# A two-layer graph kernel: W loaded by head, score products merged and put first, row words broadcast by transposes, the last h copied later

## The edit

W comes in four loads, one for each head, behind the loads of the attention vectors; TensorE waits for one head at a time. The score product of a tile stands ahead of its h product; its matmuls of x's high part with the high and the low part of the small matrix are one matmul of 16 columns, so there are 8 score matmuls in a tile where there were 12, and DVE adds the two groups of 8 columns with a reduction. The scale is no longer applied in that copy but later, in the operations on the maximum and the shifted scores. The broadcast of the row words is written as transposes. The last tile's h is copied after the words are made, and the mean's product goes to bank 1 and its copy behind those of R.

```diff
-            sp.dma_start(W_raw[:, :, 0:C - FH], W_rows[:, :, FH:C]).then_inc(s_w0, HALVES)
-            sp.dma_start(W_raw[:, :, C - FH:C], W_rows[:, :, 0:FH]).then_inc(s_w0, HALVES)
             for k, a in enumerate((a_self, a_neighs)):
                 sp.dma_start(a_raw[k * H:(k + 1) * H, :], a.rearrange("a h f -> (a h) f")).then_inc(s_av, HALVES)
+            for h in range(H):
+                hh = (h + 1) % H
+                sp.dma_start(W_raw[:, :, h * FH:(h + 1) * FH], W_rows[:, :, hh * FH:(hh + 1) * FH]) \
+                  .then_inc(s_w0[h], HALVES)
...
-            act.wait_ge(s_hm, 1)
-            nc.scalar.activation(hmean[:, FH:C], ps[:, 2, 0:C - FH], ACT.Copy, scale=1.0 / (XS * WS))
-            nc.scalar.activation(hmean[:, 0:FH], ps[:, 2, C - FH:C], ACT.Copy, scale=1.0 / (XS * WS)).then_inc(s_hmc, 1)
-
...
-            for n in range(AHEAD):
+            for n in range(2):
                 kh_high(0, kh_order(n))
             for b in range(NRB):
                 act.wait_ge(s_rb, b + 1)
                 n = min(C, CW - b * C)
                 nc.scalar.activation(R[:, 0, b * C:b * C + n], ps[:, 4 + b, 0:n], ACT.Copy).then_inc(s_rbc, 1)
+            for n in range(2, AHEAD):
+                kh_high(0, kh_order(n))
+            act.wait_ge(s_rt, 1)
+            nc.scalar.activation(r_T, ps[0:H * NT, 0, 0:P], ACT.Copy).then_inc(s_rtc, 1)
+            act.wait_ge(s_hm, 1)
+            nc.scalar.activation(hmean[:, FH:C], ps[:, 1, 0:C - FH], ACT.Copy, scale=1.0 / (XS * WS))
+            nc.scalar.activation(hmean[:, 0:FH], ps[:, 1, C - FH:C], ACT.Copy, scale=1.0 / (XS * WS)).then_inc(s_hmc, 1)
...
+            def copy_scores(i, s):
+                L = i + s * Q
+                dve.wait_ge(s_sc, i * 2 + s + 1)
+                nc.vector.tensor_reduce(sn[:, :, L:L + 1].rearrange("p h a -> p (h a)"),
+                                        ps[:, 4 + s, 0:4 * H].rearrange("p (a n) -> p n a", a=2), AX_X, ALU.add)                   .then_inc(s_sn, 1)
...
-                nc.vector.tensor_scalar(sn[:, :, ds(L, 1)].rearrange("p h a -> p (h a)"), ps[:, 4 + s, 0:2 * H],
-                                        1.0 / (XS * WS), None, ALU.mult).then_inc(s_hev, 1)
...
-            copy_h(Q - 1, 1)
-
-            dve.wait_ge(s_hev, NT)
+            copy_scores(Q - 1, 1)
+
+            S_SCALE = 1.0 / (XS * WS)
+            dve.wait_ge(s_sn, NT)
             nc.vector.tensor_reduce(top[:, 0:H], sn[:, H:2 * H, :], AX_X, ALU.max).then_inc(s_top, 1)
             dve.wait_ge(s_topa, 1)
+            nc.vector.tensor_scalar(topa[:, 0:H], topa[:, 0:H], S_SCALE, None, ALU.mult).then_inc(s_tops, 1)
+            dve.wait_ge(s_tops, 1)
...
             nc.vector.tensor_scalar(words_lo, flat_rest, VS, None, ALU.mult).then_inc(s_low, 1)
+            copy_h(Q - 1, 1)
...
-                for k in range(KT):
-                    x_hi, x_lo = (hT16_a[:, s, part, k * P:(k + 1) * P] for part in range(2))
-                    split_product(ps[:, 2 + s, :], x_hi, x_lo, W16[:, 0, k, :], W16[:, 1, k, :], k)
-                    ins = split_product(ps[:, 4 + s, 0:2 * H], x_hi, x_lo, wa16[:, 0, k, :], wa16[:, 1, k, :], k)
+                parts = [[hT16_a[:, s, part, k * P:(k + 1) * P] for part in range(2)] for k in range(KT)]
+                for k, (x_hi, x_lo) in enumerate(parts):
+                    nc.tensor.matmul(ps[:, 4 + s, 0:4 * H], x_hi, wa16[:, k, :, :].rearrange("p a n -> p (a n)"),
+                                     start=(k == 0), stop=False, skip_group_check=True)
+                    ins = nc.tensor.matmul(ps[:, 4 + s, 0:2 * H], x_lo, wa16[:, k, 0, :], start=False,
+                                           stop=(k == KT - 1), skip_group_check=True)
+                ins.then_inc(s_sc, 1)
+                for k, (x_hi, x_lo) in enumerate(parts):
+                    ins = split_product(ps[:, 2 + s, :], x_hi, x_lo, W16[:, 0, k, :], W16[:, 1, k, :], k)
                 ins.then_inc(s_mm, 1)
...
-            pe.wait_ge(s_w0, 2 * HALVES)
             for h in range(H):
+                pe.wait_ge(s_w0[h], HALVES)
                 for k in range(KT):
                     ins = nc.tensor.transpose(ps[:, 4 + h, k * P:(k + 1) * P], W_raw[:, k, h * FH:(h + 1) * FH],
                                               ident[:, :])
...
-                ins = nc.tensor.matmul(ps[:, 4 + m // KT, m % KT * P:(m % KT + 1) * P],
-                                       words[:, 0, 0, m:m + 1].to_broadcast([P, P]), ident[:, :], start=True, stop=True)
+                ins = nc.tensor.transpose(ps[:, 4 + m // KT, m % KT * P:(m % KT + 1) * P],
+                                          words[:, 0, 0, m:m + 1].to_broadcast([P, P]), ident[:, :])
...
             pe.wait_ge(s_ones, 1)
-            pe.wait_ge(s_hmc, 1)
             pe.wait_ge(s_rbc, NRB)
-            pe.wait_ge(s_rtc, 1)
+            pe.wait_ge(s_hev, NT)
```

More of the change, by code:

```diff
@@ L152, in gnn_two_layers @@
         r_T = aux[0:H * NT, NP // 4:NP // 4 + P]
-        hsum16 = view(work, 3 * CW, 2, KT, P, dt=F16)
+        hsum16 = view(work, KT * C, 2, KT, P, dt=F16)
         adj8_a = view(work, 4 * CW - NP // 4, NP, dt=U8)
@@ L208, in gnn_two_layers @@
         aT = sb("aT", [P, 2 * H], F32)
-        wa16 = sb("wa16", [P, 2, KT, 2 * H], F16)
+        wa16 = sb("wa16", [P, KT, 2, 2 * H], F16)
         ident = sb("ident", [P, P], F32)
@@ L280, in gnn_two_layers @@
         s_adj = [sem(f"adj_half{s}_loaded") for s in range(2)]
-        s_w0 = sem("w0_loaded")
+        s_w0 = [sem(f"w0_head{h}_loaded") for h in range(H)]
         s_av = sem("a_loaded")
@@ L306, in gnn_two_layers @@
         s_lo = sem("hT_low_done")
+        s_sc = sem("scores_product_done")
         s_mm = sem("h_product_done")
         s_hev = sem("h_copied")
+        s_sn = sem("scores_copied")
+        s_tops = sem("tops_scaled")
         s_g = sem("adj_half_transposed")
@@ L689, in _ @@
             relu(0, 0, 0, x_src, a_used)
-            act.wait_ge(s_w0, 2 * HALVES)
+            for h in range(H):
+                act.wait_ge(s_w0[h], HALVES)
             nc.scalar.activation(W16[:, 0, :, :], W_raw, ACT.Copy, scale=WS).then_inc(s_wh, 1)
@@ L749, in w_high @@
                                          scale=WS).then_inc(s_wtc[0], 1)
-            act.wait_ge(s_rt, 1)
-            nc.scalar.activation(r_T, ps[0:H * NT, 1, 0:P], ACT.Copy).then_inc(s_rtc, 1)
             for r in range(2):
@@ L851, in hT_low @@
                                                op0=ALU.mult, op1=ALU.subtract).then_inc(s_lo, 1)
+            def copy_scores(i, s):
[3 more added lines that the diff above has]
+                                        ps[:, 4 + s, 0:4 * H].rearrange("p (a n) -> p n a", a=2), AX_X, ALU.add)                   .then_inc(s_sn, 1)
             def copy_h(i, s):
+                L = i + s * Q
                 dve.wait_ge(s_mm, i * 2 + s + 1)
-                L = i + s * Q
                 nc.vector.tensor_scalar(tile_of(slots[:, 1:H + 1], L), by_head(ps[:, 2 + s, :]), 1.0 / (XS * WS), None,
-                                        ALU.mult)
-                nc.vector.tensor_scalar(sn[:, :, ds(L, 1)].rearrange("p h a -> p (h a)"), ps[:, 4 + s, 0:2 * H],
-                                        1.0 / (XS * WS), None, ALU.mult).then_inc(s_hev, 1)
+                                        ALU.mult).then_inc(s_hev, 1)
             def x_stats_src(i, s):
@@ L872, in stage_a @@
                 if not first:
+                    copy_scores(*prv(i, s))
                     copy_h(*prv(i, s))
@@ L889, in _ @@
             wa = ps[:, 3, 0:KT * 2 * H].rearrange("p (k n) -> p k n", k=KT)
-            nc.vector.tensor_scalar(wa16[:, 0, :, :], wa, WS, None, ALU.mult).then_inc(s_wl16, 1)
+            nc.vector.tensor_scalar(wa16[:, :, 0, :], wa, WS, None, ALU.mult).then_inc(s_wl16, 1)
             dve.wait_ge(s_wl16, 2)
-            nc.vector.scalar_tensor_tensor(out=wa16[:, 1, :, :], in0=wa, scalar=WS, in1=wa16[:, 0, :, :],
+            nc.vector.scalar_tensor_tensor(out=wa16[:, :, 1, :], in0=wa, scalar=WS, in1=wa16[:, :, 0, :],
                                            op0=ALU.mult, op1=ALU.subtract).then_inc(s_wl16, 2)
@@ L899, in _ @@
             copy_half(Q - 1, 1, 0, 0, s_g, s_gev)
-            copy_h(Q - 1, 1)
-            dve.wait_ge(s_hev, NT)
+            copy_scores(Q - 1, 1)
+            S_SCALE = 1.0 / (XS * WS)
+            dve.wait_ge(s_sn, NT)
             nc.vector.tensor_reduce(top[:, 0:H], sn[:, H:2 * H, :], AX_X, ALU.max).then_inc(s_top, 1)
             dve.wait_ge(s_topa, 1)
+            nc.vector.tensor_scalar(topa[:, 0:H], topa[:, 0:H], S_SCALE, None, ALU.mult).then_inc(s_tops, 1)
+            dve.wait_ge(s_tops, 1)
             tops = topa[:, 0:H].unsqueeze(2).to_broadcast([P, H, NT])
-            nc.vector.scalar_tensor_tensor(out=shifted[:, 0, :, :], in0=sn[:, 0:H, :], scalar=-1.0, in1=tops,
+            nc.vector.scalar_tensor_tensor(out=shifted[:, 0, :, :], in0=sn[:, 0:H, :], scalar=-S_SCALE, in1=tops,
```

(30 more changed lines are left out.)

## The computation

```python
def _L0_gnn_ref(x, adj, M, W, a_self, a_neighs):   # M is adj; x is relu(layernorm(x))
    h = (x @ W).reshape(-1, H, OUT_F)
    attn_s = jnp.sum(h * a_self, axis=-1)
    attn_n = jnp.sum(h * a_neighs, axis=-1)
    scores = attn_s.T[:, :, None] + attn_n.T[:, None, :]
    scores = scores * M[None, :, :]
    scores = jnp.where(scores >= 0, scores, ALPHA * scores)
    scores = jnp.where(adj[None, :, :] > 0, scores, NEG_INF)
    attention = jax.nn.softmax(scores, axis=-1)
    return jnp.einsum('hij,jhf->ihf', attention, h).reshape(-1, H * OUT_F)
```

## The kernel as it stood

| | before |
|---|---|
| time, median of 3 runs | 1074.14 us (1073.34 to 1074.67) |
| the profiled execution's own time | 1075.88 us |
| its span | 1074.1 us |
| TensorE matmuls busy | 1043.8 us (97%) |
| DVE busy | 715.1 us (67%) |
| ScalarE busy | 251.1 us (23%) |
| chain that ended last | PE 89%, DMA 3%, DVE 3%, ACT 2% |
| mean granted TensorE clock | 0.994 of full speed |

### Profiler output for the unedited kernel

The page is one execution under the profiler, slowest core; times in us unless marked ns, Lnnn a source line. Parts: engine busy times, 40 slices in busy tenths (PEclk is TensorE's granted clock), DMA queues, the critical chain, the costliest instruction groups (busy, mean ns, idle before and its releaser), DMA issues.

```text
span 1074.1 us, 26149 instructions
## 1 busy us (share of the span) xinstructions
PE 1043.8 (97%) x11386; PEld 758.8 (71%) x11386; DVE 715.1 (67%) x963; ACT 251.1 (23%) x509; POOL 106.8 (10%) x97
## 2 busy tenths in 40 slices
PE   6999899999999999999999989999999999999998
PEld 5655699999999999999999945554444444444443
DVE  5777599999898999899998878888412212112112
ACT  5888643651023010401010133333200000000000
POOL 2333000010000000000000034444200000000000
PEclk9999999999999999999999989999999999999999
DMA  6888464472010000000000032222111111111111
GB/s 227 295 289 281 167 215 163 158 218 99 2 34 3 2 34 2 34 2 34 2 31 2 2 99 99 90 96 78 54 64 40 56 43 40 59 40 42 57 40 39
DMA packets 30445, 89.52 MB, mean 83 GB/s; under 512 B 3233, under 2 KB 5393, under 8 KB 30348
## 3 DMA queue, kind: packets, MB, share of 16 engines
q1 hardware_dynamic: 26603, 81.23, 22.7%
q10 hardware_dynamic: 3744, 6.82, 1.7%
HBM read 74.36 MB, written 13.68 MB: 82 GB/s over the span
## 4 chain that ended last, share of the span: by engine, by line
PE 89%; DMA 3%; DVE 3%; ACT 2%; issue 1%; SPq 0%; ACTq 0%; POOL 0%; DVEq 0%
PE ps L1364 27%; PE ps L1272 14%; PE ps L1270 14%; PE ps L1273 13%; PE ps L1182 5%; PE ps L1183 5%; PE ps L1184 5%; DMA slots<-in_adj_dram 3%; DVE work L935 2%; PE ps L1162 2%; PE ps L1169 1%; ACT slots L731 1%; ACT work L663 1%; DMA work<-in_L_gnn_a_neighs_dram 1%; PE ps L1221 0%
## 5 line engine op out<-in xcount | busy, mean ns | idle before, releaser
L935 DVE SCALAR_TENSOR_TENSOR work<-work,words,adjT 128x1664 f32<-128x1664 f32 x208 | 405.8, 1953 | 32.4 <-PE ps L1273 29.1
L1364 PE MATMUL ps<-slots,adjT 128*128 128x512 f16 x1352 | 294.6, 379 | 0.0
L1364 PEld LDWEIGHTS ps<-slots,adjT 128*128 128x128 fp8e4 x1352 | 130.0, 96 | 164.5
L1270 PE MATMUL ps<-work 128*128 128x129 f16 x1352 | 236.3, 220 | 5.9 <-DVE work L935 5.3
L1270 PE MATMUL ps<-slots,work 128*128 128x129 f16 x1352 | 235.2, 219 | 4.2 <-DVE work L935 3.4
L1272 PE MATMUL ps<-work 128*128 128x129 f16 x1352 | 236.3, 223 | 0.0
L1273 PE MATMUL ps<-work 128*128 128x129 f16 x1352 | 236.3, 219 | 0.0
L1272 PE MATMUL ps<-slots,work 128*128 128x129 f16 x1352 | 235.2, 223 | 0.0
L1273 PE MATMUL ps<-slots,work 128*128 128x129 f16 x1352 | 235.0, 218 | 0.0
L1140 DVE SCALAR_TENSOR_TENSOR work<-ps,rcnt,work 128x512 f32<-128x512 f32 x26 | 19.5, 751 | 232.2 <-PE ps L1364 232.2
L1270 PEld LDWEIGHTS ps<-work 128*128 128x128 bf16 x1352 | 132.4, 98 | 7.8 <-issue 3.4
(11 more groups left out here) (139 smaller groups left out, 1108.0 us busy)
## 6 DMA issues: line engine op xcount, KB each, us to landing
slots<-in_adj_dram SPq DMA_DIRECT2D x25, 767.5 KB, 5.2
slots<-in_adj_dram SPq DMA_DIRECT2D x15, 896.0 KB, 4.7
aux<-in_adj_dram SPq DMA_DIRECT2D x10, 896.0 KB, 4.6
z_rows<-work ACTq DMA_DIRECT2D x26, 256.0 KB, 2.0
work<-z_rows SPq DMA_DIRECT2D x26, 256.0 KB, 2.7
aux<-in_x_dram SPq DMA_DIRECT2D x25, 256.0 KB, 3.8
work<-in_x_dram SPq DMA_DIRECT2D x25, 256.0 KB, 2.6
out_dram<-work SPq DMA_DIRECT2D x25, 256.0 KB, 2.1
```

The source lines that it names most:

```text
L935: nc.vector.scalar_tensor_tensor(out=Pt[:, s, :], in0=R[:, r % 2, :], scalar=words[:, 1, h, i + s * Q:i + s * Q + 1], in1=adjT[:, i, c * C ...
L1270: nc.tensor.matmul(acc(r, m), p_hi, high, start=(fst and m % TPB == 0), stop=False, skip_group_check=True)
L1364: ins = nc.tensor.matmul(ps[:, s, :], edges, y16[:, 0:H, j // 2 + j % 2 * Q, part, :], start=(j == 0 and part == 0), stop=(j == NT - 1 and ...
```

## Measured

New time over old: 0.9944, so faster.

| | before | after |
|---|---|---|
| time, median of 6 runs | 1074.08 us (1073.34 to 1078.21) | 1069.36 us (1068.21 to 1070.27) |
| ratio, 95% interval | | 0.9944 (0.9927 to 0.9961) |
| the profiled execution's own time | 1075.88 us | 1069.49 us |
| its span | 1074.1 us | 1067.7 us |

The change makes the kernel 4.7 us faster by the medians, 0.4%; by the ratio 0.56%, 4.2 to 7.8 us. The two profiled executions are 6.4 us apart, but the one of before lies 1.8 us above its own median, so the spans may not simply be subtracted.

A forecast was written before the change was run, and what follows sets the result against it. From the first round on TensorE is nearly gapless, so savings before it reach the end unchanged. Setup 2, first stage 0.7 and transition 2.6 sum to 5.3 us, giving 1068.8 us, range 1066.0 to 1071.8.

The forecast's parts named there:

- the three places: Setup, first stage and transition to the first round, all before TensorE runs nearly gapless: 2, 0.7 and 2.6 us.
- the transition from the first stage to the first round: Between first stage and first round: earlier words and a shorter broadcast, 2.6 us together.
- The broadcast as fp32 transposes: In the transition: the row words' broadcast takes 1.6 us instead of 2.96, with ScalarE's bank copies following closely.
- The scores first and the last h later: In the transition: words ready near 119.6 instead of 121.3; the mean's products hold TensorE, so broadcast starts 1.2 us earlier.
- The setup: Before the first stage: W's transposes and DVE's copies of the first heads go under W's load, 2 us.
- The merged score products: In the first stage: four short matmuls fewer per tile, 0.1 us each tile, counted as 0.7 of 2.6 us.
- The rival of a slower kernel: Setup and first stage: W's 512-byte pieces delay later loads by some 5 us, ending at 1077 us; slower: 0.03.

## Review

### Why the prediction was right, and where it was not

The forecast was 1068.8 us with a range of 1066.0 to 1071.8; the kernel took 1069.36 us where the kernel before took 1074.08. The direction and the size were right. The terms did not all come out, and that the sum came so near is in part luck: the profiles show 3.0 us of the gain, all in one of the three places, and the rest could not be placed.

**The main cause: the transition from the first stage to the first round is 3.0 us shorter.** From the transposition of the sum for the mean, which stands in TensorE's order just ahead of the last tile's products, to the first attention tile it took 12.3 us before and 9.35 us after, and 9.36 us in a second profile of the changed kernel. TensorE is nearly gapless from that tile on, so this arrives at the end: from the first tile on, the five profiled executions without a stretch of half clock in the first round took 945.2 to 945.5 us, whatever their code, the three with one 946.4 to 948.5.

- *The broadcast as fp32 transposes* was put at 1.4 us by the duration of the fp32 transposes of x. With the matmuls put back alone, the broadcast took 3.06 us instead of 1.58 and the first tile came 1.26 us later behind its start; with the transposes put alone into the kernel before it came 1.3 us sooner. The step was right. (The kernel before took 4.23 us from the start of the broadcast to the first tile and two others with matmuls 4.01, so 0.2 of the 3.0 us is the spread of this distance.) The row says why: a word column is one record as a transpose and two as an fp32 matmul (13 against 26). The Trainium skill, "TensorE: Matmul & The Clock Gate", Terms, has the transpose mode as 4 times faster for FP32; here the whole broadcast was 1.9 times as fast, 3.06 to 1.58 us, and the measurement decides.
- *The scores first and the last h later* were put at 1.2 us, because TensorE's products for the mean would be in the way once the words are ready. That is what is seen: in the changed kernel the words' low parts end at 118.92 us and the broadcast starts at 119.47, with no wait for the words. Measured it was 1.5 us, and with the order of the products and copies put back alone the way to the broadcast was 8.01 us instead of 6.60. The last 0.1 us fits the four short matmuls that the merging leaves out of the last tile. On DVE 2.0 us were won (from the mean's transposition to the end of the low parts 8.03 us before, 6.05 after), and 0.5 of them were lost behind the mean's products.
- *The setup* was put at 2 us, and this is the step that missed: the runs show no gain of that size for it. It had W's transposes move under the load, which they did, and took that for time at the end. There the chain had led from the second attention vector, which landed at 8.4 us, over the transposes; with the vectors loaded first TensorE starts earlier, and the chain goes over ScalarE's high part of W. Two things were missed. W as a whole arrives later by head: ScalarE's high part of W, which needs all of it, started at 8.4 to 8.9 us in the four profiles with four loads and at 7.3 to 7.9 us in the four with two. The last of the four loads is issued at 3.44 us, the last of the two at 1.67. The Trainium skill, "DMA: Bandwidth & Descriptors", Specifications, gives 512 bytes as the smallest transfer at line rate, and the pieces are of that size; no run here tells the pieces' size from the later issue. So the first cast (ScalarE's conversion of the first half row of the adjacency matrix to bytes) came only 0.8 us earlier in the mean of four profiles each (13.8 against 14.6 us). And behind it the first stage waits for loads of x and of the adjacency matrix: in the first profile of the changed kernel the lead over the kernel before was 1.2 us at the first cast, gone at the fifth (1.1 us behind), and 0.0 at the last. The clock differs there too: from 16 to 20 us it was granted at 0.57 in the kernel before, at 0.50 in this profile and at 1.00 in the second one of the changed kernel, so these leads are not those of the loads alone. With W in two loads again and all else changed, the kernel took 1070.1 us beside 1069.4, and the last cast started at 110.62 us against 110.63. The loads by head are worth 0.3 to 0.5 us by the ratios to the kernel before, which is not told from nothing; the intervals are some 2 us wide to each side.
- *The merged score products* were put at 0.7 us. The eight matmuls of a tile take 0.20 us from start to start where twelve took about 0.3, as argued. Whether it reaches the end was not settled by a profile: with W in two loads it was 95.3 and 95.5 us from the first to the last cast without the merging, and 95.5 and 96.3 with it, so no shorter; the last cast and the mean's transposition lie in the same range.

**What stays open.** The transition gives 3.0 us; the medians of the two comparisons of the changed kernel with the one before give 4.7 and 6.3 us, the intervals of the ratios together 3.9 to 7.8. So about 1 us or more came from elsewhere, the setup or the first stage if it is not the chance of the clock behind them. The kernel before with only the transposes put in and the changed one with only its order of scores and copies put back differ by 0.2 us in the transition, and by 2.7 us in the median (1073.73 and 1071.07): what they do not share is the loads by head, the merging, and the order of ScalarE's work on the mean. The loads by head need not be the cause: with W in two loads and all else changed the kernel was still 5.0 us under the kernel before. Nor is it plainly the merging: with the merged and early scores and ScalarE's new order but W and the broadcast as before, the median was 2.4 us lower, where the transition accounts for 1.7. No profile shows where the rest is, since the first stage alone varies by more from one execution to the next, and the merging was not timed alone.

**The rival of a slower kernel**, in which the loads of W hold back the loads behind them, is partly real: ScalarE gets the whole of W about 1 us later. Loads of x took 3.9 to 4.5 us in the four profiles with four loads and 3.6 to 4.2 in those with two, medians over the whole first stage, so the loads of W are not shown to be the reason. It did not cost 5 us: the first cast still starts 0.8 us earlier.

### What to carry to other kernels

An earlier start ahead of a stage that waits for its loads may be worth nothing by itself, as none of it was seen here at the stage's end; look for the next place at which one engine waits for another and nothing is being loaded, as between two stages, and count there. When such a place is shortened, ask what else the engine has queued: here the products for the mean took back 0.5 of 2.0 us. And where a noisy stage lies between the start and the place of interest, measure a distance from a mark behind that stage; here the way from the mean's transposition to the broadcast held to 0.1 us between profiles with the same order in seven of eight, and the way from there to the first tile to about 0.2, while absolute times moved by 3 us.

### What the runs showed of the hardware that was not expected

- The same instructions in the first stage took a different time in each execution: the last cast started between 108.75 and 112.22 us in two kernels that are the same up to there. In the kernels before and after the stage moves 285 to 306 GB/s between 40 and 100 us, with the DMA engines 82 to 87% busy.
- A stretch of 3.4 us at a granted clock of 0.50 (1.2 GHz) stood in the first steps of the first round in three of eight profiles, behind a gap of TensorE of 3.0 to 3.4 us that all eight have. The first four steps took 1.2 to 1.6 us longer with it, as they are bound by TensorE. Two more stood around 624 and 634 us in the profile of the kernel before (granted clock 0.86 from 616 to 640 us) and none there in that of the changed kernel, and behind 621 us the kernel before took 1.5 us longer. That these two stretches cost it is likely but not shown: with the changed kernel's scores put late, one stood there as well (0.93 over the same 24 us), and the time behind the first attention tile was 945.5 us as without it. None of this is what the change does. The clock should be looked at before two spans are subtracted.
